# Order of the shared expert's steps, and the layout of the one-hot tables, in a two-layer mixture-of-experts kernel

**Trace summary.** The page is one execution under the profiler, slowest core; times in us unless marked ns, Lnnn a source line. Parts: engine busy times, 40 slices in busy tenths (PEclk is TensorE's granted clock), DMA queues, the critical chain, the costliest instruction groups (busy, mean ns, idle before and its releaser), DMA issues. The chain is left out here.

```text
span 1985.6 us, 31822 instructions
## 1 busy us (share of the span) xinstructions
PE 1745.8 (88%) x11154; PEld 1543.6 (78%) x11154; DVE 1407.0 (71%) x2519; ACT 1031.1 (52%) x2084; POOL 828.3 (42%) x868
## 2 busy tenths in 40 slices
PE   5899999999999989999959899998389793999990
PEld 4788888888888878888848788887267682999990
DVE  4665465456434988777757987776799787788876
ACT  4344334334323434655555355554587462888882
POOL 2132232232222114777721257776231141888840
PEclk9999999999998999999979999999699885999995
DMA  4100000000012331666653236664700023788858
GB/s 159 64 1 11 11 5 5 11 11 0 11 57 93 110 114 55 211 191 197 196 175 124 76 112 192 194 185 152 250 33 1 1 75 122 232 276 274 268 176 264
DMA packets 147065, 233.01 MB, mean 117 GB/s; under 512 B 28162, under 2 KB 103172, under 8 KB 141956
## 3 DMA queue, kind: packets, MB, share of 16 engines
q1 hardware_dynamic: 123332, 167.04, 25.7%
q0 software_dynamic: 23616, 64.52, 10.9%
HBM read 175.65 MB, written 55.33 MB: 116 GB/s over the span
## 5 line engine op out<-in xcount | busy, mean ns | idle before, releaser
L183 POOL TENSOR_TENSOR spare_g<-neg_half 128x1 f32<-128x1 f32 x80 | 22.9, 287 | 577.6 <-ACT a_sg L553 141.3
L172 PE MATMUL bank<-gT_hi,w_hi 128*128 128x512 f32 x592 | 244.5, 413 | 0.0
L172 PE MATMUL bank<-gT_hi,w_lo 128*128 128x512 f32 x592 | 235.9, 398 | 0.0
L172 PE MATMUL bank<-gT_lo,w_hi 128*128 128x512 f32 x592 | 234.9, 397 | 0.0
L1817 POOL DMA_INDIRECT got<-b_rows,b_gather_i x168 | 170.7, 1016 | 65.8 <-issue 50.6
L1607 DVE TENSOR_TENSOR gT_lo<-bank,gT_hi 128x512 fp32r<-128x512 f32 x148 | 97.0, 690 | 132.7 <-ACT gT_hi L1430 102.4
L1460 ACT ACTIVATE m_hi<-gs 128x512 fp32r<-128x512 f32 x116 | 73.0, 633 | 124.1 <-DVE gs L1614 67.6
L172 PE MATMUL bank<-w_hi,m_hi 128*128 128x256 f32 x464 | 131.2, 283 | 5.2 <-DVE sent L1636 5.2
L172 PEld LDWEIGHTS bank<-gT_hi,w_lo 128*128 128x128 f32 x592 | 112.4, 190 | 27.2
L172 PE MATMUL bank<-w_lo,m_hi 128*128 128x256 f32 x464 | 131.0, 282 | 0.0
L172 PE MATMUL bank<-w_hi,m_lo 128*128 128x256 f32 x464 | 130.7, 282 | 0.0
(11 more groups left out here) (455 smaller groups left out, 5721.4 us busy)
## 6 DMA issues: line engine op xcount, KB each, us to landing
v_raw<-in_units SPq DMA_DIRECT2D x39, 1024.0 KB, 5.3
w_raw<-in_units SPq DMA_DIRECT2D x56, 256.0 KB, 4.0
shared<-in_units SPq DMA_DIRECT2D x40, 256.0 KB, 3.4
b_rows<-x SPq DMA_DIRECT2D x16, 512.0 KB, 3.1
got<-b_rows SPq DMA_DIRECT2D x16, 512.0 KB, 4.4
close_back<-b_kept SPq DMA_DIRECT2D x16, 512.0 KB, 6.2
d_back<-d_kept SPq DMA_DIRECT2D x16, 512.0 KB, 8.7
w_raw<-b_folded SPq DMA_DIRECT2D x26, 256.0 KB, 4.3
```

The costliest lines, as they stand in the source:

```text
L172: ins = pe.matmul(out, a, b, start=first and n == 0, stop=last and n == of - 1)
L183: eng.tensor_tensor(b.spare_g[:, i:i + 1], b.neg_half[:, 0:1], b.neg_half[:, 0:1], ALU.mult)
```

**Timings so far.**

| what | us |
| --- | --- |
| profiled execution, its own time | 1987.42 |
| its span | 1985.6 |
| PE busy | 1745.8 (88%) |
| DVE busy | 1407.0 (71%) |
| ACT busy | 1031.1 (52%) |
| POOL busy | 828.3 (42%) |
| chain: transposes of one sorted block to the next's | 1355.78 to 1365.09 |
| own-number table on POOL, first mixture | 4.42 each, 8 of them |
| first gather of the second mixture issued | 1678.97 |

**Task.**

```python
# layer 0: two rounds (j = 0, 1), 6 experts and 2 shared ones
_, ids = top_k(gate + gate_bias[j], 2)
h = xf @ exp_Wup[e] + exp_bup[e]
h = silu(h @ exp_Wg[e] + exp_bg[e]) * h
eo = h @ exp_Wdown[e] + exp_bdown[e]
z = (weights * eo).sum(e) + share_out          # the shared expert on every row
y = xf + z
xf = y * rsqrt(mean(y * y) + EPS) * norm_w[j]  # input of the next round
# layer 1: attention, then 8 experts, again the best two of each row
```

**Modification.** Two "old" steps instead of one stand behind the sorted ones. The one-hot tables and all their operands become bfloat16, with pairs of neighbouring columns innermost, and TensorE reads one column of a pair with a stride of two. The own-number half of `hot_id` is written whole by VectorE in both mixtures. In the second mixture the first block waits for its own two gathers on a semaphore of its own, not for the four of its group.

```diff
-TURN_COLS = 8
+HOT_RUN, HOT_RUNS = 2, PICKS * N // P // 8
-LATE = 1
+LATE = 2
+def hot_numbers(table):
+    return table.unsqueeze(1).broadcast_to([P, HOT_RUNS, table.shape[1], HOT_RUN])
+def hot_cols(values, n):
+    return values.rearrange("p (a b) -> p a b", b=HOT_RUN).unsqueeze(2).broadcast_to([P, HOT_RUNS, n, HOT_RUN])
...
-            ins = pe.matmul(B[6][:, 0:2 * NQB], b.hot_in[:, col, :], b.hot_id[:, col, :, :].rearrange("p a q -> p (a q)"), start=col == 0, stop=col == COLS // 4 - 1)
+            run, at = col // HOT_RUN, col % HOT_RUN
+            ins = pe.matmul(B[6][:, 0:2 * NQB], b.hot_in[:, run, :, at], b.hot_id[:, run, :, :, at].rearrange("p a q -> p (a q)"), start=col == 0, stop=col == COLS // 4 - 1)
...
-    v.tensor_tensor(b.hot_at[:, :, :], mid(b.disp[:, DISP["iotaq"]][:, 0:NQB], COLS // 4), spread(b.at_f[:, cs], NQB), ALU.is_equal).then_inc(r.hot_at.sem, 1)
-    v.tensor_tensor(b.hot_in[:, :, :], mid(b.disp[:, DISP["iota"]], COLS // 4), spread(b.in_f[:, cs], P), ALU.is_equal).then_inc(r.hot_in.sem, 1)
+    v.tensor_tensor(b.hot_at, hot_numbers(b.iotaq_h[:, 0:NQB, :]), hot_cols(b.at_h[:, cs], NQB), ALU.is_equal).then_inc(r.hot_at.sem, 1)
+    v.tensor_tensor(b.hot_in, hot_numbers(b.iota_h), hot_cols(b.in_h[:, cs], P), ALU.is_equal).then_inc(r.hot_in.sem, 1)
+    v.wait_ge(r.hot_at.sem, r.hot_at.at(4 * rnd + j))
+    v.tensor_tensor(b.hot_id[:, :, 0], b.hot_at, hot_cols(b.turn_h[:, cs], NQB), ALU.mult).then_inc(r.hot_turn.sem, 1)
...
-        g.tensor_tensor(b.hot_id[:, :, 0, :], b.hot_at[:, :, :], spread(b.disp[:, DISP["turn"]][:, cs], NQB), ALU.mult).then_inc(r.hot_turn.sem, 1)
...
-        v.tensor_tensor(b.hot_id[:, mine, 0, :], b.hot_at[:, mine, :], spread(table("turn")[:, mine], nq), ALU.mult).then_inc(r.hot_turn.sem, 1)
+        v.tensor_tensor(b.hot_id[:, runs, 0], b.hot_at[:, runs], hot_cols(b.turn_h[:, cs], nq), ALU.mult).then_inc(r.hot_turn.sem, 1)
...
-        for col in range(cs.start + TURN_COLS, cs.stop):
-            act.activation(b.hot_id[:, col, 0, :], b.hot_at[:, col, :], ACT.Copy, scale=float(col))
...
-        pe.wait_ge(r.gathered[n % 6].sem, r.gathered[n % 6].at(n // 6, 16 * gathers_of(n)))
+        if k == 0:
+            pe.wait_ge(r.first_rows.sem, r.first_rows.at(0))
+        else:
+            pe.wait_ge(r.gathered[n % 6].sem, r.gathered[n % 6].at(n // 6, 16 * gathers_of(n)))
```

More of the change, by code:

```diff
@@ L1463, in hot_part @@
         act.wait_ge(r.hot_at.sem, r.hot_at.at(4 * rnd + j))
-        act.activation(b.hot_id[:, :, 1, :], b.hot_at[:, :, :], ACT.Copy, scale=b.disp[:, DISP["p1"]]).then_inc(r.hot_part.sem, 1)
+        act.activation(b.hot_id[:, :, 1], b.hot_at, ACT.Copy, scale=b.disp[:, DISP["p1"]]).then_inc(r.hot_part.sem, 1)
     for j, now, after, third in turn_steps(rnd):
@@ L1712, in tables_vector @@
     v.wait_ge(link.sem, link.next())
+    v.tensor_copy(b.iota_h, spread(b.disp[:, DISP["iota"]], HOT_RUN)).then_inc(link.sem, 1)
+    v.wait_ge(link.sem, link.next())
+    v.tensor_copy(b.iotaq_h, spread(b.disp[:, DISP["iotaq"]], HOT_RUN)).then_inc(link.sem, 1)
+    v.wait_ge(link.sem, link.next())
+    v.tensor_copy(b.turn_h, b.disp[:, DISP["turn"]]).then_inc(link.sem, 1)
+    v.wait_ge(link.sem, link.next())
     v.tensor_scalar(b.junk[:, 0, :], b.junk[:, 0, :], float(NS), None, ALU.mult).then_inc(link.sem, 1)
@@ L1765, in places_vector @@
     v.wait_ge(link.sem, link.next())
-    v.tensor_copy(b.in_f, b.in_i).then_inc(link.sem, 1)
+    v.tensor_copy(b.in_h, b.in_i).then_inc(link.sem, 1)
     v.wait_ge(link.sem, link.next())
-    v.tensor_copy(b.at_f, b.at_i).then_inc(link.sem, 1)
+    v.tensor_copy(b.at_h, b.at_i).then_inc(link.sem, 1)
     v.wait_ge(link.sem, link.next())
@@ L1803, in b_gpsimd @@
 def b_gpsimd(g, b, s, r, dram, rnd):
-    def hot(j):
-        cs = slice(j * COLS // 4, (j + 1) * COLS // 4)
-        g.wait_ge(r.hot_at.sem, r.hot_at.at(4 * rnd + j))
-        g.tensor_tensor(b.hot_id[:, :, 0, :], b.hot_at[:, :, :], spread(b.disp[:, DISP["turn"]][:, cs], NQB), ALU.mult).then_inc(r.hot_turn.sem, 1)
     def gathers(k):
@@ L1830, in b_gpsimd @@
             prep_rs_gpsimd(g, b, r, t)
-    for j in range(4):
-        hot(j)
     g.wait_ge(r.gather_at.sem, r.gather_at.at(rnd))
@@ L2430, in dispatch_vector @@
         cs = slice(j * COLS // 4, (j + 1) * COLS // 4)
-        mine = slice(cs.start, cs.start + TURN_COLS)
-        v.tensor_tensor(b.hot_at[:, cs, :], mid(table("iotaq")[:, 0:nq], COLS // 4), spread(b.at_f[:, cs], nq), ALU.is_equal).then_inc(r.hot_at.sem, 1)
-        v.tensor_tensor(b.hot_in[:, cs, :], mid(table("iota"), COLS // 4), spread(b.in_f[:, cs], P), ALU.is_equal).then_inc(r.hot_in.sem, 1)
+        runs = slice(j * HOT_RUNS, (j + 1) * HOT_RUNS)
+        v.tensor_tensor(b.hot_at[:, runs], hot_numbers(b.iotaq_h[:, 0:nq, :]), hot_cols(b.at_h[:, cs], nq), ALU.is_equal).then_inc(r.hot_at.sem, 1)
+        v.tensor_tensor(b.hot_in[:, runs], hot_numbers(b.iota_h), hot_cols(b.in_h[:, cs], P), ALU.is_equal).then_inc(r.hot_in.sem, 1)
         v.wait_ge(r.hot_at.sem, r.hot_at.at(j))
-        v.tensor_tensor(b.hot_id[:, mine, 0, :], b.hot_at[:, mine, :], spread(table("turn")[:, mine], nq), ALU.mult).then_inc(r.hot_turn.sem, 1)
+        v.tensor_tensor(b.hot_id[:, runs, 0], b.hot_at[:, runs], hot_cols(b.turn_h[:, cs], nq), ALU.mult).then_inc(r.hot_turn.sem, 1)
     d_residual_vector(v, b, r, NB - 1)
@@ L2460, in dispatch_tensor @@
         for col in range(j * COLS // 4, (j + 1) * COLS // 4):
-            ins = pe.matmul(b.bank[2][:, 0:2 * nq], b.hot_in[:, col, :], b.hot_id[:, col, :, :].rearrange("p a q -> p (a q)"), start=col == 0, stop=col == COLS - 1)
+            run, at = col // HOT_RUN, col % HOT_RUN
+            ins = pe.matmul(b.bank[2][:, 0:2 * nq], b.hot_in[:, run, :, at], b.hot_id[:, run, :, :, at].rearrange("p a q -> p (a q)"), start=col == 0, stop=col == COLS - 1)
     ins.then_inc(r.inverse.sem, 1)
@@ L2466, in dispatch_scalar @@
     for j in range(4):
-        cs = slice(j * COLS // 4, (j + 1) * COLS // 4)
+        runs = slice(j * HOT_RUNS, (j + 1) * HOT_RUNS)
         act.wait_ge(r.hot_at.sem, r.hot_at.at(j))
-        for col in range(cs.start + TURN_COLS, cs.stop):
-            act.activation(b.hot_id[:, col, 0, :], b.hot_at[:, col, :], ACT.Copy, scale=float(col))
-        act.activation(b.hot_id[:, cs, 1, :], b.hot_at[:, cs, :], ACT.Copy, scale=b.disp[:, DISP["p1"]]).then_inc(r.hot_part.sem, 1)
+        act.activation(b.hot_id[:, runs, 1], b.hot_at[:, runs], ACT.Copy, scale=b.disp[:, DISP["p1"]]).then_inc(r.hot_part.sem, 1)
 W1, W2 = KD * HID, KH * D
@@ L2513, in gathers @@
             q = n * GROUP * QBD + c
-            g.indirect_dma_start(b.got[n % 6][:, c, :], None, rows, bass.IndirectOffsetOnAxis(b.gather_i[:, q:q + 1], 0)).then_inc(r.gathered[n % 6].sem, 16)
+            landed = r.first_rows if q < QBD else r.gathered[n % 6]
+            g.indirect_dma_start(b.got[n % 6][:, c, :], None, rows, bass.IndirectOffsetOnAxis(b.gather_i[:, q:q + 1], 0)).then_inc(landed.sem, 16)
     def scatters(k):
@@ L2804, in program @@
         b.disp = sb(after_a, "disp", [P, NDISP])
+        b.iota_h, b.iotaq_h = sb(after_a, "iota_h", [P, P, HOT_RUN], BF16), sb(after_a, "iotaq_h", [P, NQ, HOT_RUN], BF16)
+        b.turn_h = sb(after_a, "turn_h", [P, COLS], BF16)
         b.before, b.every = sb(after_a, "before", [P, P], BF16), sb(after_a, "every", [P, P], BF16)
@@ L2820, in dispatch_buffers, with hot_buffers @@
             b.where = sb(scope, n + "where", [P, E, NT])
-            b.slot_f, b.in_f, b.at_f = (sb(scope, n + what, [P, COLS]) for what in ("slot_f", "in_f", "at_f"))
+            b.slot_f = sb(scope, n + "slot_f", [P, COLS])
+            b.in_h, b.at_h = (sb(scope, n + what, [P, COLS], BF16) for what in ("in_h", "at_h"))
             b.slot_i, b.in_i, b.at_i = (sb(scope, n + what, [P, COLS], I32) for what in ("slot_i", "in_i", "at_i"))
             b.found, b.source, b.padding = (sb(scope, n + what, [P, w]) for what, w in (("found", 2 * nq), ("source", nq), ("padding", nq)))
-        def hot_buffers(scope, name, nq, cols):
-            b.hot_in, b.hot_at = sb(scope, name + "_hot_in", [P, cols, P], BF16), sb(scope, name + "_hot_at", [P, cols, nq], BF16)
-            b.hot_id = sb(scope, name + "_hot_id", [P, cols, 2, nq], BF16)
+        def hot_buffers(scope, name, nq, runs):
+            b.hot_in, b.hot_at = sb(scope, name + "_hot_in", [P, runs, P, HOT_RUN], BF16), sb(scope, name + "_hot_at", [P, runs, nq, HOT_RUN], BF16)
+            b.hot_id = sb(scope, name + "_hot_id", [P, runs, 2, nq, HOT_RUN], BF16)
         with ExitStack() as sc:
@@ L2850, in program @@
                 b.junk = sb(over, "junk", [P, 2, D])
-            hot_buffers(sc, "b", NQB, COLS // 4)
+            hot_buffers(sc, "b", NQB, HOT_RUNS)
             b.shared = sb(sc, "shared", [P, NB, KD, TB])
@@ L2892, in program @@
             with ExitStack() as e:
-                hot_buffers(e, "d", NQD, COLS)
+                hot_buffers(e, "d", NQD, 4 * HOT_RUNS)
```

(3 more changed lines are left out.)

**Outcome.** Change in run time: -0.6%.

The kernel takes 1976.78 us (median of 4 runs, 1974.82 to 1979.12) against 1989.45 us before in the same session: a ratio of 0.994, with a 95% interval of 0.9928 to 0.9952. The profiled execution's span is 1973.0 us against 1985.6, 12.6 us less.

A forecast was written before the change was run, and what follows sets the result against it. The prediction took TensorE to bound both rounds of the first mixture layer. Its terms, -4.4 - 6 - 6.7 - 1.9 = -19 us of 1989.7, gave 1971 us, between 1962 and 1982.

The forecast's parts named there:

- The second step behind the sorted blocks: At the seams of both first-layer rounds: 9.3 us more cover for each last sorted block, less stalls at the first; net -4.4 us.
- a stall of 6.7 and 7.5 us at the first sorted block: At each round's start TensorE waits for gathered rows: about 6.7 us in the first round, 7.5 us in the second.
- The 19.0 us behind the second round: TensorE's wait after the second round of the first mixture layer, claimed long enough to pay 9.3 us.
- The smaller wait behind the first round: TensorE's 16.5 us wait after the first round, claimed long enough to pay 9.3 us.
- Tables in the two rounds: A round's first one-hot table waits 2.7 us on VectorE, not GpSimd's 4.4 us: some 6 us off TensorE's 8.3 us wait.
- Tables in the second mixture: Four serial table groups in the second layer fall from 4.3 us each to 2.65 us at double rate: -6.7 us.
- The double rate: One-hot tables on VectorE: two-byte operands in adjacent pairs run about twice as fast, an estimate that no row shows.
- First block after two gathers: Second layer: first block's transposes start 2.5 us earlier, though the second block still waits for all four gathers: -1.9 us.

**Why the prediction's sum came out too high.**

The prediction was 1971 us, from a gain of 19 us in four terms; the kernel went from 1989.45 to 1976.78 us. The time lies in the stated range, and the direction held; of the four terms, the one for moving a step came out with the wrong sign. The main cause of the gain is the one-hot tables written by VectorE from two-byte pairs: with one shared-expert step behind the sorted blocks, as before, and the rest of the change kept (the tables, and the first block's own wait in the second mixture), the kernel took 1973.63 us against 1988.63 (ratio 0.9917, interval 0.9903 to 0.9931); with the whole change but four-byte operands it took 2000.43, more than before; and the second step behind, put alone into the kernel before, made it slower, 1991.74 us against 1988.63 (ratio 1.0013, 1.0004 to 1.0022). Whether two-byte operands would have done it without the layout in pairs is not shown.

- **The second step behind the sorted blocks: predicted -4.4 us, measured +2.1 in the stretches and about +2.6 alone. This is the term that failed.** Its gain was priced at one step of 9.3 us per round and its price at a stall of 6.7 and 7.5 us at the first sorted block. The stalls themselves were near, 6.73 and 6.75 us. What was left out is what a stall leaves behind it. In the first round the granted clock was 0.50 of full speed in the 3.4 us after the stall. In the second it was 0.50 in the 3.8 us after it and 0.88 in the next 5 us (before, 1.00 throughout):

```profile
777.10:780.50 3.40, 3.40 (x12) 3.06 (x13) 1.49 (x3) 1.71 (x3) 2.59 (x3) 0.50 0.40 116
1148.00:1154.40 6.40, 6.40 (x49) 5.54 (x47) 6.23 (x15) 2.45 (x4) 0.27 (x1) 1.00 0.00 1
1161.20:1165.00 3.80, 3.76 (x13) 3.40 (x14) 1.85 (x3) 1.71 (x3) 2.89 (x4) 0.50 0.37 104
1165.00:1170.00 5.00, 5.00 (x32) 4.49 (x32) 3.27 (x6) 1.09 (x2) 3.79 (x4) 0.88 0.33 105
```

  (Window, length, busy time of PE, PEld, DVE, ACT and POOL, granted clock, DMA share, GB/s, in the changed kernel.) The two steps from the first sorted block's transposes took 21.9 us there and 21.2 in the first round, against 19.6 in the kernel before: 1.6 to 2.3 us more. So a round pays 6.7 + 1.6 to 2.3 = 8.3 to 9.1 us. With the wait taken away, by gathering the first sorted block with row numbers known ahead (that block then works on other rows), the kernel took 1958.0 us, 18.8 us less: the stall and what follows it cost 9.4 us a round. What the order of the steps gives is somewhat less: from one step behind, where there is no stall (1973.63 us), to two without the stall (1958.0) it is 15.6 us, 7.8 a round, and 8.1 and 8.6 us from the indices to the next rows weighed in the two profiled executions. So the 9.3 us priced were not far off, and the step as it stands in the change costs more than it gives.
- **The 19.0 us behind the second round were not the wait that the step fills.** TensorE first waits there for the fetched rows and transposes a little; only then do the 19.0 us begin, in which the other engines work on rows that have landed. In the kernel before:

```profile
1396.08 1.12 PE L2184 MATMUL bank<-ident,mod 128*128 128x128 f32 x4 [9.93 <-DMA x_old<-b_x]
1416.23 1.97 PE L2149 MATMUL bank<-ident,m_hn 128*128 128x128 f32 x8 [19.04 <-ACT m_hn L1913]
```

  After the change they are 3.96 and 19.51 us: the first gave way by 6.0 us, much as the wait behind the first round did by 5.7, and the second not at all. The prediction read the wrong row, but its sum did not suffer by it, as there were 9.9 us to fill.
- In the profiled execution of the changed kernel the fetch behind the second round was slower as well. From the last fetch's issue to landing the chain of waits has 6.06 us before and 7.49 after, 1.4 us:

```profile
1389.98 6.06 DMA x_old<-b_x
```

```profile
1386.31 7.49 DMA x_old<-b_x
```

  (Start, duration, what; first the kernel before, then the changed one.) This is not a price of the moved step: the same fetch took 6.10 to 6.34 us in the four experiments, three of which have two steps behind. Without it the moved step's stretches are +0.7 us.
- **The smaller wait behind the first round was no gain.** It fell from 16.5 to 10.8 us, but the last sorted block's result was no earlier when counted from the round's indices: written 994.30 - 771.62 = 222.7 us after them before, 992.23 - 769.48 = 222.8 after. TensorE's idle time had moved from the end of the round to its middle.
- **Tables in the two rounds: predicted -6 us, measured 2 x 4.0 less 1.9 us.** Predicted was TensorE's wait for GpSimd's 4.42 us table at the first of four groups, and that wait did fall about so, from 8.3 us to 1.4. The stretch from the first table to the indices fell by more, since VectorE's queue sets it: before, it took 44.67 and 44.68 us in the two rounds although TensorE waited 4.7 us for the table in one and 3.6 in the other, and VectorE was busy for 41.3 us of it in both. On VectorE's queue the first group became 1.9 us shorter, and each of the other three 0.7, as 3.84 us of tables per group became 2.93. With the operands in four bytes the stretch is 46.6 us and VectorE busy for 46.0 of it.
- **The 1.9 us are the later start of the first table, which the prediction put at nothing.** Three new copies (0.29, 0.25 and 0.20 us on VectorE) stand before it and delay an operand that TensorE then waits for, and the stretch behind that wait ran at half the clock. In the kernel before, TensorE doesn't wait there and the clock is 1.00 (the second window):

```profile
677.69 0.51 PE L172 MATMUL bank<-gT_hi,w_hi 128*128 128x512 f32 x1 [0.77 <-DVE gT_lo L1618]
678.10:681.50 3.40, 3.40 (x10) 2.65 (x9) 3.40 (x9) 0.69 (x1) 0.00 (x0) 0.50 0.40 137
678.50:682.00 3.50, 3.50 (x21) 2.94 (x20) 3.46 (x14) 2.25 (x5) 0.01 (x1) 1.00 0.44 150
```

  All four kernels with the copies have this wait (0.76 to 0.77 us) and the 3.4 us at 0.50, the two without them have neither. From just before the copies to the table of chosen experts (`b_picked`) the kernel took 43.9 us in place of 41.6, about 2.4 more for 0.74 us of copies; it had come there 0.5 us earlier.
- **Tables in the second mixture: predicted -6.7 us, measured -7.8** from the first table to the first gather. The double rate was taken: 2.28 us became 1.22 for 2048 columns. The tables are 6.9 us of the 7.8, near the forecast (whose four groups of 4.3 less 2.65 us make 6.6, not 6.7). The rest, 0.95 us, is not theirs: TensorE's last sixteen products took 1.29 us in place of 2.24, at a granted clock of 1.00 in place of 0.50 (the first window is the kernel before):

```profile
1674.77:1677.01 2.24, 2.24 (x16) 1.93 (x16) 1.10 (x2) 0.00 (x0) 0.00 (x0) 0.50 0.00 0
1663.87:1665.16 1.29, 1.28 (x16) 1.08 (x16) 1.09 (x2) 0.00 (x0) 0.00 (x0) 1.00 0.75 274
```

  With the operands in four bytes the stretch took 24.2 us, and the kernel 2000.43. The Trainium skill's page "VectorE: DVE Perf Modes", section "What auto-detection actually checks", says that an operation with two tensor inputs reaches the mode 2×_1P, two elements per cycle by the page's table, if every tensor is 16-bit with step ±1. The trace agrees: 1219 ns against 2284 for the same 128x2048 table, and one input of the two in four bytes (the own numbers) was enough to lose it, 1551 ns against 851.
- **First block after two gathers: predicted -1.9 us, measured about -0.8.** Its transposes start 2.5 us sooner behind the first gather, but the stretch from there to the end is 1.7 us longer, and TensorE waits 1.44 us more for the second block, which still needs all four gathers. That this wait is the whole reason is argued; this part wasn't tried alone.

In sum: +2.1 - 8.0 + 1.9 - 7.8 - 0.8 = -12.6 us, the difference of the two spans. Of the 6.4 us between that and the predicted 19, the moved step accounts for 6.5 (4.4 forecast as gain, 2.1 lost). The misses of the other terms, 2.0 and 1.1 us better and 1.9 and 1.1 worse than forecast, cancel, and that is luck.

**What to carry to other kernels.**

When a step is moved from one seam to another, measure both seams from the same event: a wait that gets shorter at the end of a stage is no gain if the stage itself got longer. Price a new stall of TensorE by its length plus the slow clock behind it: here 6.7 us cost about 9. Look for the same behind short waits: 0.74 us of copies cost 2.4. Compares that build one-hot tables ran almost twice as fast once all operands were two bytes wide and the repeated operand was laid out so that two neighbouring elements are real neighbours (the width was shown to be needed, the layout was not tried apart); look for them wherever VectorE is the fullest engine, even when TensorE's waits name another.

**What the runs showed of the hardware that was not expected.**

- TensorE read the pair layout with a stride of two at almost no cost: a product of 168 columns took 237 ns against 236 before, its weight load 97 against 98, and sixteen of them in a row 1.38 to 1.39 us against 1.32 to 1.34 at a granted clock of 1.00.
- ScalarE's share of the table, 1344 two-byte elements per partition, kept its time in the new layout (1416 against 1417 ns); only VectorE gained from it.
- After an idle TensorE of 6.73 and 6.75 us the granted clock stood at 0.50 of full speed, the 1.2 GHz level, at the start of the work behind it.
